# A routed expert layer beside causal attention on one core: the first head quad's operands spread by TensorE, seven quads masked on TensorE, and the scatter and the experts moved to earlier slots

### What does this kernel compute?

```python
x = L0_attn_x                                  # (8, 512, 128), float32
xn = layernorm(x)
# attention: 16 heads of 8 channels, rotary embedding on q and k
q, k, v = rope(xn @ Wq), rope(xn @ Wk), xn @ Wv
scores = where(causal, q @ k.T / sqrt(8), -inf)
a = softmax(scores) @ v @ Wo
# 8 experts of hidden size 512, 512 places each, the best 2 experts of each of the 4096 tokens
logits = relu(xn @ rw1 + rb1) @ rw2 + rb2
vals, ids = top_k(logits, 2); w = softmax(vals)
disp[e, pos] = xn of the tokens that chose e   # in token order, what is over 512 is dropped
eo = relu(disp @ ew1 + eb1) @ ew2 + eb2
y = sum over the 2 choices of eo[id, pos] * w * kept
out = x + a + y
```

### What was edited?

The first quad's operands are no longer brought into place by DMAs: GpSimd builds 0/1 matrices (`spread`), and for each of `Q` and `K` and each of the 4 heads three matmuls put the three parts on their 72 rows in PSUM, from where ScalarE and VectorE copy them in turn. The other three quads of batch 0 come through DRAM like those of later batches. 16 matmuls on a constant tile stand at the head of TensorE's program, and the router's and projection's work of the lead-in is put in another order, part of it among the first scores or in slots 0 to 2. For the quads 8 to 14 the mask of the second scores is added by a matmul of TensorE, and GpSimd does no masks there. The scatter takes slots 75 to 152 (73 to 169 before), and the experts begin at slots 165 to 273, 15 or 16 apart (182 to 273, 13 apart).

```diff
     AHEAD = 7
+    WARM = 16
...
     ROUTED_FIRST = 2
-    ROUTER_AT = [None] * ROUTED_FIRST + [0, 9, 18, 27, 36, 45]
-    EXPERT_AT = [182, 195, 208, 221, 234, 247, 260, 273]
+    ROUTER_AT = [None] * ROUTED_FIRST + [2, 11, 20, 29, 38, 47]
+    EXPERT_AT = [165,181,196,212,227,243,258,273]
...
+
+    MASKED_BY_PE = range(8, 15)
...
-        def rows_of_part(w, i, copy):
...
-
-            first = i * PARTS * DK + copy if w == 0 else copy * PARTS * DK + i
-            rows = (Q, K)[w][first:first + PARTS * (DK - 1) + 1:PARTS]
-            return rows.rearrange("p j h n -> p (j h) n")
+        def diagonal(cols, unit):
...
+
+            if len(unit) == 1:
+                return cols[:, 0:P].rearrange("p (k n) -> p k n", k=1), 1
+            step = unit[1][2] // P
+            return cols[:, 0:TS * P].rearrange("p (k n) -> p k n", k=TS)[:, 0:step + 1:step, :], 2
+
+        def masked_before(g):
...
+
+            return NU * len([q for q in range(g) if q not in MASKED_BY_PE])
...
+
+        LED = [(w, h) for w in range(2) for h in range(4)]
+
+        def first_rows(m):
+            w, h = LED[m]
+            return (Q, K)[w][0:MROW, 0, h, :], bank_a[m % 3][0:MROW, :]
...
-                sp.wait_ge(s["qk_stored"], 64 * b)
+                sp.wait_ge(s["qk_stored"], 64 * (b + 1))
...
             sp.dma_start(K[MROW:MROW + 2].rearrange("p j h (a n) -> p (j h a) n", n=P), onesb[:]).then_inc(s["rows_set"], 16)
-            spread(0, 0)
-            spread(1, 0)
-            spread(0, 1)
-            spread(0, 2)
...
                 load_x(b)
+            store_parts(0, 0)
+            store_parts(0, 1)
+            for j in range(1, QUADS):
+                load_slot(0, j)
...
-            def ropes_first(b, w, bank, turned):
+            def ropes_first(b, w, bank, turned, between=None):
...
                 v.tensor_tensor(rope[:, 2 * w, :], bank[:], cosT[:], ALU.mult).then_inc(s["rope_mul"], 1)
+                if between is not None:
+                    normalise(between)
...
             for w in range(2):
-                ropes_first(0, w, (bank_a[1], bank_proj)[w], (bank_a[2], bank_o)[w])
+                ropes_first(0, w, (bank_a[1], bank_proj)[w], (bank_a[2], bank_o)[w], (1, None)[w])
...
                 split(0, w, 2)
-            normalise(1)
...
             v.tensor_copy(identb[:], ident[:]).then_inc(s["masks_cast"], 1)
-            moments(2)
-            for w in range(2):
-                ropes_first(1, w, bank_proj, bank_o)
+            for m in range(1, len(LED), 2):
+                dve.wait_ge(s["spread_ready"], m + 1)
+                rows, found = first_rows(m)
+                v.tensor_copy(rows, found).then_inc(s["placed_dve"], 1)
...
                 rowmax(0, 0, a)
+                if a == 8:
+                    keep_logits(0)
             negate(0, 0)
-            normalise(2)
-            keep_logits(0)
+            for w in range(2):
+                ropes_first(1, w, bank_proj, bank_misc)
+            moments(2)
...
                 rowmax(0, 1, a)
+                if a == 2:
+                    normalise(2)
...
                         n = NU * g + u
-                        at_least(pool, s["exp_done"], n + 1)
-                        tile, pattern = diagonal(probs[:, j % 2, u * 512:(u + 1) * 512], unit)
-                        p.affine_select(out=tile, in_=tile, compare_op=ALU.is_ge, fill=0.0, base=0, pattern=pattern,
-                                        channel_multiplier=-1).then_inc(s["probs_masked"], 1)
+                        if g not in MASKED_BY_PE:
+                            at_least(pool, s["exp_done"], n + 1)
+                            tile, tiles = diagonal(probs[:, j % 2, u * 512:(u + 1) * 512], unit)
+                            p.affine_select(out=tile, in_=tile, compare_op=ALU.is_ge, fill=0.0, base=0, pattern=[[0, tiles], [1, P]],
+                                            channel_multiplier=-1).then_inc(s["probs_masked"], 1)
...
             p.memset(vaug[:], 1.0).then_inc(s["ones_set"], 1)
+            p.memset(spread[:], 0.0).then_inc(s["ones_set"], 1)
...
             root(1)
-            pool.wait_ge(s["part3"], 2)
-            for copy in range(PARTS):
-                p.dma_start(rows_of_part(1, 2, copy), parts[:, 1, 2, :]).then_inc(s["last_loaded"], 16)
...
+
+            pool.wait_ge(s["ident_loaded"], 16)
+            pool.wait_ge(s["ones_set"], 2)
+            channels = ident[:].rearrange("p (d h) -> p h d", h=HEADS)[:, 0:4, :]
+            for i in range(PARTS):
+                for w in range(2):
+                    rows = spread[:, w, i].rearrange("p h (i d k) -> p h i d k", i=PARTS, k=PARTS)
+                    for copy in range(PARTS):
+                        taken = rows[:, :, i, :, copy] if w == 0 else rows[:, :, copy, :, i]
+                        p.tensor_copy(taken, channels).then_inc(s["spread_set"], 1)
...
             act.wait_ge(s["biases_copied"], 1)
-            def spread(w, i):
-
-                act.wait_ge(s[("part1", "part2", "part3")[i]], w + 1)
-                for copy in range(PARTS):
-                    act.dma_start(rows_of_part(w, i, copy), parts[:, w, i, :]).then_inc(s["first_loaded"], 16)
-
-            for h in range(2):
-                router_relu(0, h, bank_b[h % 2])
-            for k in range(2):
-                for w in range(2):
-                    part(0, w, k)
-            spread(1, 1)
-            copy_xnT(1, bank_a[0])
+            part(0, 0, 0)
+            copy_xnT(1, bank_misc)
+            router_relu(0, 0, bank_b[0])
+            part(0, 1, 0)
+            router_relu(0, 1, bank_b[1])
+            for w in range(2):
+                part(0, w, 1)
+            copy_v(0, bank_o)
+            for m in range(0, len(LED), 2):
+                act.wait_ge(s["spread_ready"], m + 1)
+                rows, found = first_rows(m)
+                a.copy(rows, found).then_inc(s["placed_act"], 1)
...
             copy_lgT(0, bank_misc)
-            copy_v(0, bank_o)
-            for h in range(2):
-                router_relu(1, h, bank_b[h % 2])
...
             act.dma_start(Q[MROW:MROW + 2, 0].rearrange("k h (t q) -> k (h t) q", q=P), negm[:, 0, :]).then_inc(m_loaded[0], 16)
-            for w in range(2):
-                part(1, w, 0)
+            for h in range(2):
+                router_relu(1, h, bank_b[h % 2])
...
             for w in range(2):
-                part(1, w, 1)
-            copy_lgT(1, bank_misc)
+                part(1, w, 0)
...
                 at_least(pe, s["rowmax_done"], n - 2)
-                if a == 0 and b > 0:
-                    pe.wait_ge(slot_loaded[j], 64 * b)
+                if a == 0 and (b, j) != (0, 0):
+                    pe.wait_ge(slot_loaded[j], 64 * (b + 1 if j else b))
                 for i, h in enumerate(heads):
...
                     pe.wait_ge(m_loaded[j], 16 * (b + 1))
-                for h, kt, c, w in UNITS[u]:
+                masked = QUADS * b + j in MASKED_BY_PE
+                for i, (h, kt, c, w) in enumerate(UNITS[u]):
                     ins = t.matmul(bank_b[u % 2][:, c:c + w], K[0:BROWS, j, h, kt * P:(kt + 1) * P], Q[0:BROWS, j, h, kt * P:S],
-                                   start=True, stop=True)
+                                   start=(i == 0 or not masked), stop=not masked, skip_group_check=masked)
+                if masked:
+                    tile, tiles = diagonal(bank_b[u % 2], UNITS[u])
+                    eye = identb[:].rearrange("p (o n) -> p o n", o=1).broadcast_to([P, tiles, P])
+                    ins = t.matmul(tile, maskb[:], eye, start=False, stop=True, skip_group_check=True)
                 ins.then_inc(s["scores_ready"], 1)
...
                 if kt == 0:
-                    pe.wait_ge(s["probs_masked"], NU * (g + 1))
+                    if g in MASKED_BY_PE:
+                        pe.wait_ge(s["exp_done"], NU * (g + 1))
+                    else:
+                        pe.wait_ge(s["probs_masked"], masked_before(g + 1))
                     pe.wait_ge(s["vaug_ready"], g + 1)
...
-                if n == 1:
+                if n == 0:
+                    pe.wait_ge(s["rope_mul"], 4)
+                    pe.wait_ge(s["sin_mul"], 4)
+                    router_out(1, bank_misc)
+                if n == 2:
                     sum_logits(1)
...
+
+            pe.wait_ge(s["onesb_set"], 1)
+            for i in range(WARM):
+                t.matmul(bank_b[1][:].rearrange("p (o n) -> p o n", n=P), onesb[:],
+                         onesb[:].rearrange("p (o n) -> p o n", o=1).broadcast_to([P, TS, P]), start=True, stop=True)
...
             pe.wait_ge(s["router_loaded"], 16 * 4)
-            for h in range(HJ):
+            pe.wait_ge(s["biases_copied"], 1)
+            turn_xn(1, bank_misc)
+            for h in range(2):
                 router_hidden(0, h, bank_b[h % 2])
-            turn_xn(1, bank_a[0])
-            for w in range(2):
-                pe.wait_ge(s["rope_mul"], w + 2)
```

(79 more changed lines are left out.)

### Where does the old version spend its time?

The page is one execution under the profiler, slowest core; times in us unless marked ns, Lnnn a source line. Parts: engine busy times, 40 slices in busy tenths (PEclk is TensorE's granted clock), DMA queues, the critical chain, the costliest instruction groups (busy, mean ns, idle before and its releaser), DMA issues.

```text
span 517.4 us, 9269 instructions
## 1 busy us (share of the span) xinstructions
PE 445.1 (86%) x3201; PEld 245.7 (47%) x3201; DVE 345.2 (67%) x753; ACT 283.5 (55%) x543; POOL 279.8 (54%) x484
## 2 busy tenths in 40 slices
PE   3658889999978888997868869999999999999785
PEld 1215444554435544554434445664665656755232
DVE  5626686866579978877947955576675666568361
ACT  1401676866664466756736736466565566566441
POOL 3310455433342289989998952375574575575640
PEclk9875999999997799999989978999999999999669
DMA  5363174632122323542534255444584475542391
GB/s 158 70 146 77 61 174 124 190 99 77 50 73 89 98 90 92 155 131 84 154 87 125 76 155 150 134 87 105 144 192 116 84 171 131 119 89 40 78 262 36
DMA packets 64441, 59.15 MB, mean 114 GB/s; under 512 B 10402, under 2 KB 53206, under 8 KB 64394
## 3 DMA queue, kind: packets, MB, share of 16 engines
q1 hardware_dynamic: 55896, 54.00, 37.1%
q0 software_dynamic: 6896, 3.78, 5.5%
q10 hardware_dynamic: 1602, 0.77, 0.8%
HBM read 32.80 MB, written 26.12 MB: 114 GB/s over the span
## 4 chain that ended last, share of the span: by engine, by line
PE 54%; POOL 15%; issue 9%; DVE 7%; ACT 6%; DMA 6%; SPq 2%; POOLq 0%; ACTq 0%; DVEq 0%
POOL slot_rows L806 9%; PE bank L1161 9%; PE bank L1130 8%; PE bank L1149 8%; PE bank L1207 6%; PE bank L1091 6%; PE bank L1199 5%; POOL probs L842 5%; PE bank L1135 3%; DMA Q<-parts 2%; DVE rmax L564 2%; ACT probs L1009 2%; SPq L373 2%; PE bank L1181 2%; PE bank L1116 1%
## 5 line engine op out<-in xcount | busy, mean ns | idle before, releaser
L564 DVE TENSOR_REDUCE rmax<-bank 128x1 f32<-128x384 f32 (+3 forms) x352 | 212.9, 635 | 118.0 <-PE bank L1135 113.1
L1009 ACT ACTIVATE probs<-bank 128x512 f32<-128x512 f32 x320 | 185.7, 603 | 147.7 <-PE bank L1149 141.3
L842 POOL TENSOR_SCALAR_AFFINE_SELECT probs<-probs 128x256 f32<-128x256 f32 (+1 forms) x320 | 130.0, 501 | 156.5 <-ACT probs L1009 155.4
L1149 PE MATMUL bank<-Q,K 74*128 74x512 bf16 (+3 forms) x512 | 126.5, 311 | 19.1 <-ACT probs L1009 16.5
L1130 PE MATMUL bank<-K,Q 72*128 72x512 bf16 (+3 forms) x512 | 128.4, 311 | 9.4 <-DMA Q<-parts 7.0
L1135 PE MATMUL bank<-maskb,identb 128*128 128x128 bf16 (+2 forms) x352 | 88.7, 252 | 0.0
L1161 PE MATMUL bank<-probs,vaug 128*32 128x512 f32 (+3 forms) x1024 | 80.4, 456 | 7.9 <-issue 6.5
L1149 PEld LDWEIGHTS bank<-Q,K 74*128 74x128 bf16 x512 | 45.0, 101 | 84.5 <-ACT probs L1009 40.1
L806 POOL DMA_INDIRECT slot_rows<-xrow,slot x64 | 65.0, 1016 | 15.4 <-issue 10.8
L1130 PEld LDWEIGHTS bank<-K,Q 72*128 72x128 bf16 x512 | 43.8, 100 | 38.3 <-issue 15.3
L1161 PEld LDWEIGHTS bank<-probs,vaug 128*32 128x32 f32 x1024 | 32.0, 113 | 57.7 <-issue 48.9
(11 more groups left out here) (131 smaller groups left out, 398.5 us busy)
## 6 DMA issues: line engine op xcount, KB each, us to landing
Q<-q_dram SPq DMA_DIRECT2D x28, 288.0 KB
K<-k_dram SPq DMA_DIRECT2D x84, 96.0 KB
o_dram<-osb SPq DMA_DIRECT2D x28, 256.0 KB
q_dram<-parts SPq DMA_DIRECT2D x7, 384.0 KB
k_dram<-parts SPq DMA_DIRECT2D x21, 128.0 KB
ffn_rows<-w2s SPq DMA_DIRECT2D x9, 256.0 KB, 3.7
slot_rows<-w2s SPq DMA_DIRECT2D x8, 264.0 KB, 3.9
dsp<-slot_rows SPq DMA_DIRECT2D x8, 264.0 KB
```

The source lines that it names most:

```text
L564: v.tensor_reduce(rmax[:, j % 2, :].rearrange("p (h t) -> p h t", t=TS)[:, heads[0]:heads[-1] + 1, qt], bank_a[n % 3][:, 0:len(heads) * ke ...
L842: p.affine_select(out=tile, in_=tile, compare_op=ALU.is_ge, fill=0.0, base=0, pattern=pattern, channel_multiplier=-1).then_inc(s["probs_ma ...
L1009: a.activation(probs[:, j % 2, u * 512:(u + 1) * 512], bank_b[u % 2][:], ACT.Exp, scale=SCALE).then_inc(s["exp_done"], 1)
L1149: ins = t.matmul(bank_b[u % 2][:, c:c + w], K[0:BROWS, j, h, kt * P:(kt + 1) * P], Q[0:BROWS, j, h, kt * P:S], start=True, stop=True)
```

### How long did it take before?

| what | value |
|---|---|
| time, median of 3 runs | 519.77 us (516.58 to 520.08) |
| the profiled execution: its time, its span | 519.16 us, 517.4 us |
| TensorE busy | 445.1 us, 86% |
| VectorE busy | 345.2 us, 67% |
| ScalarE busy | 283.5 us, 55% |
| GpSimd busy | 279.8 us, 54% |
| granted TensorE clock, mean | 0.937 |
| share of the chain that ended last: TensorE, GpSimd | 54%, 15% |
| GpSimd masks of probabilities (L842), 320 | 130.0 us, mean 501 ns |
| scatters of token rows (L806), 64 | 65.0 us, mean 1016 ns |

### What was predicted before the run?

Two stretches were taken to bind: the lead-in, with TensorE waiting for DMAs, and the scatter, with GpSimd full. Gains of 6, 7 and 3 us sum to 16 of 519.8 us, giving about 504 us, range 492 to 514.

### Did it help?

Run time went up by 6.6%.

The changed kernel takes 554.1 us (median; 551.35 to 560.07) against 519.7 us before, a ratio of 1.066 (95% interval 1.063 to 1.069): slower by 34 us. The profiled execution has a span of 549.5 us (517.4 before).

A forecast was written before the change was run, and what follows sets the result against it.

The forecast's parts named there:

- net gain about 6 us: Lead-in: spreading matmuls start first scores some 10 us sooner; about 6 us of router and projection matmuls move among scores.
- GpSimd is the full engine: Scatter stretch, 181.3 to 297.1 us: GpSimd limits, busy 27.08 of 30 us, TensorE 23.68; 70 masks leaving free 35 us.
- the 64 scatters no longer wait for exponentials there, so they end well before slot 150: Scatter stretch: with masks off GpSimd, scatters finish early; TensorE's work of 103 us then limits the 116 us; gain 7 us.
- The first expert no longer waits for scatter and load: At the first expert, where TensorE was busy 25.50 of 30 us at clock 0.83: that wait goes, gain 3 us.
- The mask matmuls, 6 us on TensorE: Second scores of quads 8 to 14: 70 masks cost TensorE about 0.09 us each in the mean, 6 us in all.
- The other side named in the forecast: TensorE already limits behind the scatter; masks and matmuls add to its 445 us, lead-in gain is eaten: 526 us; slower 0.06.

### Why was the prediction wrong?

The forecast was 504 us, faster by 16 us, from three gains: 6 us in the lead-in, 7 us in the stretch of the scatter, 3 us at the first expert. The kernel takes 554.1 us against 519.7.

**The main cause.** The change took GpSimd's wait for each exponential away together with the masks of the quads 8 to 14. With little left to wait for, GpSimd issued the scatters there in runs, one every 1.28 us (27 of them between 199.8 and 234.2 us), and beside such a run the other engines hardly moved: matmuls that needed nothing new started one every 0.7 to 2.1 us, and one exponential started 8.3 us after the matmul that it waited for had ended. The slots 80 to 149 went from 82.0 to 132.2 us, which is more than the whole loss. The wait put back alone gave 526.0 us; a memset of 0.55 us behind each scatter and no wait gave 524.6 us; memsets in place of 57 of the 64 scatters, with small gaps between them, gave 502.7 us (this kernel leaves out most token rows, so its time tells only of the stalls). The same memsets without gaps gave 548.1 us, but in another way: two VectorE operations were held for 29.3 and 10.3 us, which the changed kernel does not show. The waits of ScalarE's exponentials for a semaphore whose setter the profile cannot name go with the runs: 33.6 us in total with up to 27 scatters in a row, 31.9 us with up to 22 (scatter and experts in their old slots, no wait), 5.4 us with up to 8 (the wait put back), 4.1 us with up to 5 (the wait put back and the old slots), and none in the kernel before or where a mask or a memset stood behind each scatter. So it is scatters without a break, not the mask matmuls and not GpSimd's being busy as such. Whether the missing break or the faster pace does it, and by which path a run of scatters holds the others up, no run showed.

**The lead-in, "net gain about 6 us".** Right. The forecast was that matmuls spread the first quad's operands sooner than DMAs did, less some router work that moves among the scores. The first second scores start 9.2 us sooner, and 7.8 us of that are left at slot 80.

**"GpSimd is the full engine" and "the 64 scatters no longer wait for exponentials there, so they end well before slot 150".** This step failed: it was to gain 7 us, and the slots 80 to 149 lost 50. The first half read a busy share (27.08 of 30 us, with TensorE at 23.68) as the limit of the stretch. That row, from 250 to 280 us, takes in the longest quad of the stretch (16.4 us, where the others took 10.3 to 12.3); from 190 to 220 us of the same trace GpSimd was busy for 27.14 us, but TensorE for 26.53 and VectorE for 26.13. With no masks and one scatter left on GpSimd, and memsets in place of the other scatters, the slots 80 to 149 took 76.8 us, against 82.0 before: the limit was near TensorE's already, and taking masks of 35 us away could give some 5. The second half took the free run of the scatters as a gain, when it was the harm. The masks between the scatters had been the breaks beside which the other engines went on. Nor did the scatters end well before slot 150 (310.1 us): the last started at 314.5 us, 139 us after the first. Wherever a wait, a mask or a memset held them apart, if only in part, all 64 took 108 to 120 us from the first to the last, against 115.8 before.

**The fewer slots.** Not priced at all in the forecast: the change gave the scatters 78 slots instead of 97. Going from these 78 slots to 95, with the experts' slots moved back too, took the time from 554.1 to 538.5 us without the wait and from 526.0 to 511.8 us with it. With the wait, 10 of these 14 us lie in slots 80 to 149, before any expert begins. More scatters in a quad make longer runs of them (up to 8 against 5), and the scatters leave less of TensorE's work to be done beside them; how much of the 10 us is due to either, no run showed.

**"The first expert no longer waits for scatter and load", a gain of 3 us.** Right in its sign: from slot 150 on the kernel is 10.3 us shorter than before. TensorE's wait of 4.1 us for the first expert's load is gone, and the quad in which it stood takes 14.0 us instead of 20.1. The earlier slots of the experts were not needed for it: with the old ones back the part from slot 150 on took 239 us as well (249.7 before). It could not make up for the 50 us lost ahead of it.

**The mask matmuls, 6 us on TensorE.** Not measured on their own. In slots 80 to 149 TensorE was busy for 71.2 us with them, in the run with spaced memsets in place of scatters, and for 68.3 us in the kernel before, which makes an estimate of 3 us. The run with the wait and the old slots, mask matmuls included, took 511.8 us, 8 us less than the kernel before, so they were not what made the change slow. The other side named in the forecast (TensorE overloaded, 526 us) was not what happened either: TensorE was idle for 0.37 to 0.52 of the slow quads.

### What carries over to other kernels?

Before you take work off an engine, look at what else hangs on its instructions: a wait in front of them may be all that paces what comes behind, so keep the wait when the work moves. Put something between indirect DMAs of GpSimd (here a mask or a memset of about 0.5 us was enough), and plan their slots by the pace that this leaves (1.7 to 1.9 us each here, from the first to the last), not by the pace of a run (1.28 us). A high busy share of one engine beside a nearly full other one says little on what the stretch would be without it; the floor of the other engines has to be estimated first (here 11.0 us a quad on average, where the kernel before took 11.7).

### What did the hardware show?

A run of scatters (128 rows each, 0.97 us busy and 0.30 us apart) slows the issue on TensorE, and makes ScalarE, VectorE and SyncE go on late after what they waited for has ended, although the DMA engines are busy to only 0.17 to 0.20 in these quads. From 212 to 218 us, within the run of 27, the scatters' packets took 1.6% of the 16 DMA engines' time and no other queue moved anything, and the stall was there all the same. With a memset of 0.55 us behind each scatter, TensorE was busy 10.1 to 10.4 us in quads of 10.4 to 11.9.

A run of 27 memsets on GpSimd, one every 0.95 us and each 1.01 us long, so that they overlap, and the unbroken work just ahead of it kept one VectorE operation on SBUF alone from ending for 29.3 us; with 1.06 us from one memset to the next no VectorE operation was held so. The Trainium skill, page "SBUF — State Buffer", section "SBUF: two separate sides", says that GpSimd and a VectorE operation in a 2-port mode share a port pair as an exclusive lock, held for the whole instruction by the one that starts first. The trace agrees that one blocks the other fully (no row shows the mode of this VectorE operation), but the block lasted for a run of GpSimd's instructions, not for one.

The granted clock of TensorE fell to 0.63 on average in quad 9, mostly its lower level of 1.2 GHz, where TensorE was busy 18.75 of 39.3 us, and was back at 1.00 (2.4 GHz) in quad 11; so a stall costs a little more behind its end: quad 10, with TensorE busy all the time, took 13.8 us at 0.71.
